# Sparsemax cross-attention and a mixture of experts on one core: the functions of every engine called in another order, the first turns written out one by one

### What does this kernel compute?

```python
def sparsemax(x):              # per token and head, over 77 keys
    zs = -jnp.sort(-x, axis=-1)
    cssv = jnp.cumsum(zs, axis=-1) - 1.0
    ...
    return jnp.clip(x - tau, 0.0)

scores = jnp.einsum('bhqd,bhkd->bhqk', qh, kh) * scale
attn = sparsemax(scores)
out = jnp.einsum('bhqk,bhkd->bhqd', attn, vh)
x = x + out @ Wo + bo                       # after a layer norm of x
...
logits = jnp.einsum('btd,ed->bte', x, gate_w)        # second layer norm
_, idx = jax.lax.top_k(logits + lb_bias, K)          # 2 of 8 experts
hidden = jnp.square(jax.nn.relu(x @ w1[e]));  expert_out = hidden @ w2[e]
x = x + weighted sum of the experts + a shared expert
```

### Which lines change?

No function's instructions change, and every function is called as often as before. What changes is the order of the calls on PE, ACT, DVE and POOL. SP's order is the same. The turns up to b = 5 are written out in a function `fill()` on each engine (some 60 to 200 calls), and `turn` now starts at b = 6 and ends at b = 19, with a sixth age, `aged` (b-4); the point at which a turn is cut differs, so that one turn of the new text is not the same stretch as one of the old. Three waits are added for the written-out part (layer 1 of the first experts and the first square wait for the last context pairs), which are about events of the first turns alone.

The new `turn` of DVE, PE and POOL (the old ones stand above):

```diff
-            for b in range(-1, NB + 3):
...
+            for b in range(6, NB + 4):
...
# vector
+                round_step(b - 1, q, 1)
+                old_gates(b - 3, q, 4)
+                old_gates(b - 3, q, 5)
+                late_gate(b - 2)
                 round_sum(b - 1, q, 2, 0)
                 old_gates(b - 3, q, 6)
                 round_fold(b - 1, q, 2, 0)
                 round_sum(b - 1, q, 2, 1)
+                round_fold(b - 1, q, 2, 1)
                 late_weights(b - 2)
-                round_fold(b - 1, q, 2, 1)
+                round_lean(b - 1, q, 2)
                 round_count(b - 1, q, 2)
                 round_step(b - 1, q, 2)
                 old_gates(b - 3, q, 7)
                 old_gates(b - 3, q, 8)
-                new_stats(b + 1, q)
                 last_sum(b - 1, q, 0)
                 last_sum(b - 1, q, 1)
                 last_step(b - 1, q)
+                new_stats(b + 1, q)
                 mid_magnitude(b - 1, q)
                 new_tau(b, p, 0)
-                mid_tolerance_sum(b - 1)
+                old_gates(b - 2, p, 1)
                 new_tau(b, p, 1)
+                mid_tolerance_sum(b - 1)
                 mid_verdict(b - 1)
-                old_gates(b - 2, p, 1)
+                round_sum(b, p, 0, 0)
                 late_verdict(b - 1)
                 late_settle(b - 1, q)
-                round_sum(b, p, 0, 0)
-                round_lean(b, p, 0)
                 old_gates(b - 2, p, 2)
+                old_finish(b - 3, q)
                 round_fold(b, p, 0, 0)
                 round_sum(b, p, 0, 1)
                 round_fold(b, p, 0, 1)
+                round_lean(b, p, 0)
                 round_count(b, p, 0)
                 round_step(b, p, 0)
-                round_lean(b, p, 1)
-                old_finish(b - 3, q)
                 old_gates(b - 2, p, 3)
+                round_lean(b, p, 1)
+                round_sum(b, p, 1, 0)
                 late_residual(b - 1, q)
                 late_stats(b - 1, q)
-                round_sum(b, p, 1, 0)
                 round_fold(b, p, 1, 0)
-                round_sum(b, p, 1, 1)
                 round_fold(b, p, 1, 1)
+                round_sum(b, p, 1, 1)
                 round_count(b, p, 1)
-                round_step(b, p, 1)
-                old_gates(b - 2, p, 4)
-                old_gates(b - 2, p, 5)
-                round_lean(b, p, 2)
-                late_gate(b - 1)
# gpsimd
-                new_rstd(b)
-                mid_subtract(b - 2, p, 0)
-                mid_tolerance(b - 2, p)
-                mid_subtract(b - 2, p, 1)
-                subtract(b - 1, q, 0, 0)
-                subtract(b - 1, q, 0, 1)
-                new_residual(b - 1, q)
+                new_rstd(b - 2)
+                subtract(b - 3, q, 2, 0)
+                subtract(b - 3, q, 2, 1)
...
+                subtract(b - 3, q, 3, 0)
+                subtract(b - 3, q, 3, 1)
+                new_residual(b - 2, p)
+                mid_subtract(b - 3, q, 0)
+                mid_subtract(b - 3, q, 1)
+                mid_tolerance(b - 3, q)
+                subtract(b - 2, p, 0, 0)
+                subtract(b - 2, p, 0, 1)
```

More of the change, by code:

```diff
@@ L234, in xattn_moe_kernel, with turns @@
         N_CONSTS = 8
-        def turns(eng, turn):
-            for b in range(-1, NB + 3):
-                turn(b, b % 2, 1 - b % 2, ahead=b < NB - 1, new=0 <= b < NB, mid=0 <= b - 1 < NB, late=0 <= b - 2 < NB,
-                     old=b >= 3)
+        def turns(turn):
+            for b in range(6, NB + 4):
+                turn(b, b % 2, 1 - b % 2, ahead=b < NB - 1, new=b < NB, mid=b - 1 < NB, late=b - 2 < NB, old=b - 3 < NB, aged=b - 4 < NB)
         @block.sync
@@ L444, in turn @@
[L444 to L455 removed]
+            fill()
+            turns(turn)
         @block.scalar
@@ L597, in turn @@
+            def turn(b, p, q, ahead, new, mid, late, old, aged):
+                if late:
+                    late_turned(b - 2, p, 0)
+                    late_turned(b - 2, p, 1)
+                if new:
+                    new_norm(b, p)
                 if late:
@@ L676, in turn @@
                 if mid:
-                    late_turned(b - 1, q, 0)
-                    late_turned(b - 1, q, 1)
-                if ahead:
-                    new_norm(b + 1, q)
-            turns(act, turn)
+                    late_norm(b - 1, q)
+            fill()
+            turns(turn)
         @block.tensor
@@ L952, in turn @@
                 if late:
-                    layer2(b - 2, 3)
-                if b == 0:
-                    pair_values(4)
+                    layer1(b - 2, p, 6)
+                if ahead:
+                    new_turned(b + 1, 0)
                 if late:
-                    layer1(b - 2, p, 6)
                     layer1(b - 2, p, 7)
                     layer2(b - 2, 4)
-            turns(pe, turn)
+                    layer1(b - 2, p, 8)
+                    layer2(b - 2, 5)
+                if mid:
+                    late_roots(b - 1)
+            fill()
+            turns(turn)
         @block.vector
@@ L1185, in turn @@
+            def turn(b, p, q, ahead, new, mid, late, old, aged):
+                if mid:
+                    round_step(b - 1, q, 1)
+                if old:
+                    old_gates(b - 3, q, 4)
+                    old_gates(b - 3, q, 5)
+                if late:
+                    late_gate(b - 2)
                 if mid:
```

871 lines of the change are left out of this document (749 added, 122 removed).

### Where does the old version spend its time?

One profiled execution on the slowest core, in us unless ns is written; L12 is line 12 of the kernel. 1 busy time (PEld: TensorE's weight loads), 2 busy tenths in 40 slices (PEclk: granted clock), 3 DMA queues, 4 the chain that ended last, 5 costly groups with the idle time before them and its releaser, 6 DMA issues.

```text
span 840.3 us, 14035 instructions
## 1 busy us (share of the span) xinstructions
PE 758.6 (90%) x4512; PEld 620.8 (74%) x4512; DVE 648.4 (77%) x1827; ACT 462.0 (55%) x778; POOL 520.8 (62%) x585
## 2 busy tenths in 40 slices
PE   5668489999999999999999999999999999998998
PEld 3446368778787868787787878787877878687887
DVE  4866879798888988797978888897978888883211
ACT  3345565666556665665666565656566565554221
POOL 1656666857568666768577676668566775763100
PEclk9667789999999999999999999999999999999999
DMA  9400010101020101101020101101020101001010
GB/s 267 124 4 14 36 34 4 52 26 52 16 68 26 51 2 20 65 26 51 18 68 26 51 14 18 54 27 51 18 67 26 51 16 56 3 14 63 2 64 12
DMA packets 41050, 34.81 MB, mean 41 GB/s; under 512 B 23409, under 2 KB 38926, under 8 KB 38926
## 3 DMA queue, kind: packets, MB, share of 16 engines
q1 hardware_dynamic: 39713, 33.45, 12.8%
q10 hardware_dynamic: 1261, 0.44, 0.2%
HBM read 28.30 MB, written 4.33 MB: 39 GB/s over the span
## 4 chain that ended last, share of the span: by engine, by line
PE 30%; DVE 29%; issue 12%; SPq 12%; POOL 10%; ACT 3%; DMA 2%; DVEq 1%; ACTq 0%; POOLq 0%
SPq L274 12%; PE h_ps L850 10%; DVE fsum L1007 8%; PE y_ps L862 5%; DVE top L1000 5%; POOL over L347 3%; POOL attn L347 3%; PE m_ps L806 3%; PE m_ps L751 3%; DVE fold_a L1021 3%; PE m_ps L824 3%; DVE g L1174 2%; PE s_ps L794 2%; DVE lean L1016 2%; POOL roots L415 2%
## 5 line engine op out<-in xcount | busy, mean ns | idle before, releaser
L347 POOL TENSOR_TENSOR over<-S,tau 128x1232 f32<-128x1232 f32 x128 | 286.9, 2256 | 136.6 <-DVE tau L1043 132.0
L850 PE MATMUL h_ps<-x1nT,w_sb 128*128 128x256 f32 x1152 | 277.0, 387 | 5.2 <-DVE g L1174 4.5
L862 PE MATMUL y_ps<-w_sb,hid 128*128 128x256 f32 x1152 | 266.3, 381 | 0.0
L850 PEld LDWEIGHTS h_ps<-x1nT,w_sb 128*128 128x128 f32 x1152 | 215.4, 192 | 39.3 <-DVE g L1174 9.6
L862 PEld LDWEIGHTS y_ps<-w_sb,hid 128*128 128x128 f32 x1152 | 214.6, 190 | 29.1 <-issue 2.1
L534 ACT ACTIVATE signs<-over 128x1232 bf16<-128x1232 f32 x96 | 118.0, 1229 | 83.4 <-POOL over L347 83.2
L1007 DVE TENSOR_REDUCE fsum<-over 128x16 f32<-128x1232 f32 x96 | 136.9, 1426 | 22.1 <-POOL over L347 11.1
L592 ACT ACTIVATE hid<-g 128x512 f32<-128x512 f32 x144 | 89.7, 624 | 83.8 <-PE y_ps L862 58.2
L1174 DVE SCALAR_TENSOR_TENSOR g<-h_ps,sw_all 128x512 f32<-128x512 f32 x128 | 86.3, 684 | 61.8 <-PE h_ps L850 56.4
L347 POOL TENSOR_TENSOR attn<-S,tau 128x1232 f32<-128x1232 f32 x32 | 72.2, 2255 | 40.7 <-DVE tau L1054 40.7
L1000 DVE MAX8 top<-S 128x8 f32<-128x77 f32 x512 | 74.7, 224 | 19.4 <-ACT S L524 19.4
(11 more groups left out here) (106 smaller groups left out, 938.5 us busy)
## 6 DMA issues: line engine op xcount, KB each, us to landing
sw_all<-sw_scratch SPq DMA_DIRECT2D x16, 1024.0 KB, 4.6
x_sb<-in_x SPq DMA_DIRECT2D x16, 256.0 KB, 2.8
w_sb<-in_w SPq DMA_DIRECT2D x2, 2048.0 KB, 13.0
out_y<-wk_sb SPq DMA_DIRECT2D x16, 256.0 KB, 2.1
sw_all<-in_ctx SPq DMA_DIRECT2D x1, 1078.0 KB
v_block<-v_all SPq DMA_DIRECT2D x56, 9.6 KB
wk_sb<-in_wk SPq DMA_DIRECT2D x1, 256.0 KB, 4.2
wq_sb<-in_wq SPq DMA_DIRECT2D x1, 256.0 KB, 4.8
```

What stands on the lines that cost most here:

```text
L347: return pool.tensor_tensor(dst, S[:, p, t, :, 0:NK], tau[:, p, t].rearrange("p (h o) -> p h o", o=1).broadcast_to([P, NH, NK]), ALU.subtract)
L850: last = pe.matmul(h_ps[:, i % 2, c, :], w1_sb[:, e, k, c * P:(c + 1) * P], x1nT[:, p, k, :], start=(k == 0), stop=(k == KC - 1))
L862: last = pe.matmul(y_ps[:, t, :], hid[:, i % 2, c, t * P:(t + 1) * P], w2_sb[:, e, c, :], start=(i == 0 and t == 0 and c == 0), stop=(i == ...
```

### What were the times without the change?

| what | value |
|---|---|
| median of 3 runs | 842.86 us (839.6 to 844.82) |
| the profiled execution | 842.1 us |
| its span in the profile | 840.3 us |
| PE busy | 758.6 us, 90% |
| DVE busy | 648.4 us, 77% |
| POOL busy | 520.8 us, 62% |
| ACT busy | 462.0 us, 55% |

### Did it help?

The kernel now needs 2.3% less time.

The changed kernel takes 823.68 us (median of 4 runs, 820.71 to 824.42) against 842.91 for the kernel before (839.6 to 844.82): ratio 0.977, 95% interval 0.9741 to 0.9799. The forecast was 829.5 with a range of 813 to 844, so sign and range hold and the size is 5.8 us short. The profiled execution took 824.01, with a span of 822.2 (840.3 before).

What follows compares the result with a forecast made beforehand. PE (90% busy) was taken as the bound, with DVE and POOL's threshold chain nearly as long. 842.1 - 9.0 (turns) - 3 (start) - 1 (end) = 829.1 profiled; forecast 829.5 us, range 813 to 844.

Steps and rivals of the forecast that it cites:

- The middle: Thirteen equal turns between late_roots calls: each falls from 46.59 to 45.9 us, -9.0 us in all.
- two loops of almost the same length: Threshold chain through DVE and POOL at 45.7 us, PE's own turn at 45.5 to 45.9; 45.9 was taken.
- here the change gives back: Round-0 to round-1 step: grows from 9.7 us to near 11, as the sum now stands ahead of the residual.
- The late x: Last step to round-0 step: x's DMA wait goes in both kinds of turn, nearly all of 1.7 us won.
- The wait for OT: PE's head output waits 0.70 us a turn for ACT's copy; layer 2 of 1.73 us would cover it.
- PE's gap: PE between verdict count and late_pieces, no layer 1 there now: an added wait of 1.1 to 1.5 us a turn.
- Start: Written-out first batches: calls moved into idle gaps win 3 us, bounds -8 and +4.
- End: After the last late_roots: OT's wait and part of 3.3 us idle go, -1 us.
- The page's rule: DVE operations with two SBUF inputs and GpSimd operations exclude each other; folds beside late_rstd would cost up to 0.7 a turn.
- All of PE's waits go, 812: Rival, chance 0.12: the count is settled while PE still works, 13 x 2.0 = 26 us, total 812.
- The gap eats the gain: Rival, chance 0.25: PE waits 2.2 us, not 1.1, before late_pieces; turn stays 46.6, total 838.
- Slower, through a loop without slack: Rival, chance 0.12: loop from settling through pieces, output, residual and folds to the step lengthens; turn 47.3, total 850.

Runs made afterwards that it cites:

- e3: The changed kernel with one layer 1 (expert 3) moved back on PE between the verdict count and late_pieces: 825.85 us, turn 45.74.
- e8: e4 with the verdict moved between the two new_tau and new_stats moved behind gate 3 on DVE: 822.14 us, turn 45.31.
- e9: e8 with the layer 1 that waits for gate 2 moved behind the fourth group of late_pieces on PE: 815.64 us, turn 44.99 to 45.00.
- e12: The changed kernel with late_residual and late_stats back ahead of the first sum of round 1: 839.81 us, turn 46.62.
- e5: The changed kernel with new_stats moved back ahead of the two last sums on DVE: 826.19 us, turn 45.77.
- e10: The kernel before with only new_stats moved behind last_step on DVE: 847.95 us, ratio 1.0064, turn 46.81.
- e6: The changed kernel with layer 2 of the shared expert moved back behind late_output on PE: 843.25 us, turn 46.67.
- e11: The kernel before with only the first layer 2 of a turn moved ahead of late_output on PE: 873.63 us, ratio 1.0382, turn 48.71.
- e1: New call order for the first three batches, the order of the kernel before for all later calls: 840.77 us, ratio 0.9945.
- e2: Old call order for the first three batches, the changed kernel's order for all later calls: 839.73 us, turn 45.77.
- e4: e3 with late_verdict and late_settle also moved back ahead of the next batch's first round_sum on DVE: 832.51 us, turn 46.07.
- e7: The changed kernel with the leans of rounds 0 and 2 back beside POOL's subtracts: 837.47 us, turn 46.11 and two of 48.1.

### Why was the prediction right, and where it was short?

**The middle** (forecast -9.0, measured -9.3). The schedule that was worked out held. With zero at the round-1 step (407.51 in the turn shown):

| | forecast | after |
|---|---|---|
| round 3 starts (the new turn's POOL row at 417.40) | 9.5 | 9.9 |
| last step | 17.1 | 17.5 |
| `over` of t = 0 ends | 26.2 | 26.6 |
| pieces start | 28.8 | 29.2 |
| round-0 step | 34.8 | 35.0 |
| round-1 step | 45.7 | 45.8 |

The error of 0.4 is made in the first row: POOL waited 1.51 us for the roots' inputs (1.11 in the earlier trace rows), because DVE waits 0.93 for the sigmoid in front of the gate. Half of it is back by the round-0 step. The forecast had two loops of almost the same length that meet in `late_pieces`, 45.7 through the thresholds and 45.5 to 45.9 on PE. Both sums hold: the turn is 45.77, and PE's busy time and waits add up to 45.7. I took 45.9 from PE's bound, and that was the wrong one of the two to lean on. e3 takes 1.07 of PE's 1.27 at the pieces away and the turn stays at 45.74, so the loop through the thresholds and the settling holds it alone. e8, where the settling comes earlier, has 45.31, and e9 is bound by PE. That the mean of the thirteen turns, 45.87, lies so near to 45.9 is partly luck: four of them are longer than 45.77 by 0.3 to 0.6, and none of that was in the forecast.

**Round 0 to round 1, "here the change gives back".** The stretch is 10.8 us, as forecast (10.9), and the reason given was wrong. In the kernel before it is 9.65 in one kind of turn and 10.95 in the other, and I had read only the first. In the other, DVE waits 0.60 and 0.34 for PE's output. So nothing is given back: what I held against one old turn was the other one's length. e12 shows that putting the sum in front of the residual wins 0.85.

**The late x.** That its wait would go in both kinds of turn is right. The traces show what it hung on: SP's load of x is issued 6.5 us behind the round-1 step (414.00, the 26 transfers ahead of it) where it was 11.7 (429.93), because `old_finish` and so the store come earlier. x lands in time, and then the place of `new_stats` is worth nothing (e5). The move of `new_stats` without that of `new_rstd` makes the kernel slower (e10). My term named DVE's move and not POOL's, though it was in the diff.

**The wait for OT.** Priced at 0.70 and covered by the layer 2: right in the changed kernel, though taking it back costs 0.90 a turn (e6). I listed the earlier `old_finish` only as an earlier store. It is also what allows the layer 2 to move (e11).

**PE's gap.** 1.1 to 1.5 forecast, 1.27 measured. The swT wait of 0.55 was missing from my list. In the changed kernel the other loop sets the turn and hides it; in e9 it is the one wait left.

**Start** (forecast -3, bounds -8 and +4; measured -5.7). This is the term that was mis-sized. The first stretch gives 3.2 (100.00 to 96.78) and the second 2.5 (48.04 to 45.53). I had left the clock as it was, and it rose in both: 0.86 where it was 0.78, and 1.00 where it was 0.89 in the earlier trace rows. In the second stretch PE is busy 37.93 us where it was 41.86, for as many matmuls. In the first it is busy 61.8 of 96.8 us, against 59.6 of 100, and has two layer 1 more in it. How much the order gave by itself and how much the clock, no run separates. e1 has the same start and got 0.93 in the second stretch, e2 with the old start 0.89, so that the start alone does not bring the 1.00.

**End** (forecast -1, measured -3.1). Behind the fifteenth `late_roots` PE's waits were 3.2 (2.23 of it one wait for the verdict) and are 1.8 now, which is 1.4 of the 3.1. I had counted OT and part of the idle time, and not the verdict. The other 1.7 is work that has moved: PE has one layer 1 less to do there (144 matmul records and not 152, 78.3 us busy and not 80.0), since the new start runs one layer 1 and one layer 2 ahead. In the same way the middle has one layer 2 less (928 records and not 936). So up to 3.5 us of PE's work moved from the middle and the end into the start, which was shorter all the same.

**The page's rule.** The Trainium skill (SBUF — State Buffer, section "SBUF: two separate sides") was weighed at the folds beside `late_rstd`. In the trace after, the two folds at 448.95 took 0.89 together and the sum at 449.76 its usual 1.43, while POOL ran this power:

```profile
449.12 0.90 POOL L408 TENSOR_TENSOR f_rstd<-f_veps,neg_half_pow 128x2 f32<-128x2 f32 x1 [1.46 <-DVE f_veps L1387]
```

No price, as the row of before said, so for so small an operation of POOL the trace doesn't agree with the rule. Beside POOL's subtracts it agrees, and DVE's small operations do last longer: 1.88 for the lean of round 1 against 0.21 for that of round 0.

**The rivals.** "All of PE's waits go, 812" does not hold for this change, but e9 with 815.6 shows that most of the time was there. "The gap eats the gain" (2.2 of waiting, a turn of 46.6) is refuted by the 1.27 and the 45.77. "Slower, through a loop without slack" had the right loop: e12 and e6 sit within 0.1 of its threshold of 46.7, and each is a single call away from the changed kernel.

One caution on reading: PE's busy time per turn is 44.43 before, 43.86 after and 44.27 in e9, in single turns with the same matmuls, and I have no reason for the difference. (The mean over thirteen turns, 43.76 after, also has the one layer 2 less.) The idle share from the means (2.19 before, 2.12 after) would say that the waits hardly changed. The list of waits and the turn's length are what hold.

### What carries over to other kernels?

An order of calls is one object. A move that pays needs the consumer of what moves, on its own in-order engine, to move with it (`new_stats` with `new_rstd`), and the release of what it writes to come earlier (`layer2` with `old_finish`); alone, two of the moves made here cost 0.6% and 3.8%. The old kernel with each move and its partner was not run; that the partner was what lacked is read from the waits in e10 and e11. Before you price a move, list for every moved call who reads it and who must have freed its target, and where these stand in their queues.

When a wait on the busiest engine is filled with other work and the turn stays (e3), the wait was only the place where another loop showed. Follow that loop to what is blocked in it. Here it was the verdict beside a subtract, and e8 moved it, together with the statistics; settling earlier without that (e4) made the kernel slower.

### What did the runs show of the hardware?

A DVE operation on 32 columns beside POOL's subtract of 128x1232 takes until the subtract is over: 1.88 against 0.21 for the lean, 0.73 against 0.16 for the verdict. Beside POOL's power on 128x2 a fold of 128x640 kept its 0.48. The blocking is worth moving around: DVE's sum of busy time falls from 648.4 to 632.8 in the change, and to 605.9 in e9, with the same 1827 instructions.

The register load and its settling cost PE some 1.2 us between the count and the first transpose where DVE takes the count at once (1.22 to 1.24 in most turns after, now and then 1.52 or 1.59), and more where DVE is late (1.56 in e7). One layer 1 of 1.89 in between hides all but 0.20 of it (e3), and all of it where the verdict is early (e9).

The clock granted in the second stretch differed both with the start and with what follows it: 0.89 before and in e2, 0.93 in e1, 1.00 after and in e3 to e9 and e12. The third stretch is 1.00 before, after and in e8, and 0.88 to 0.97 in the other versions with the new start and the new turns. A wait of 1.92 us on PE in the middle of e7 was followed by 2 us at 0.50.
